# The scan's bias as a float32 tile equal in all partitions, added in evictions instead of by matmuls

## What was changed

The bias becomes `bias`, a [128, 1024] float32 tile with the same row in every partition. VectorE adds it while it moves the banks to `RHSs` (now half the size). The `b` step's ones-matrix gives the sum in all 128 rows, in two banks, and VectorE adds each to `bias`. ScalarE has all evictions to `Gsb`. For owned segments GpSimd makes `tbias = (bias + vrow) * ga` and adds it to the rows of x in `x2b` before VectorE adds the gated output. The bias matmuls in `kw`, `kw1` and `qw` are gone.

```diff
@@ schedule
+            fill[4] += [("xb", NPRE), ("xb", NPRE + 1)]
-            out += [("v", s + 1, 0, 0)] + grad[0] + [("g", s, 1), ("v", s + 1, 0, 1)] + grad[1]
+            out += [("v", s + 1, 0, 0), ("v", s + 1, 0, 1)] + grad[0] + [("g", s, 1), ("v", s + 1, 0, 2)] + grad[1]
...
-                out += [("b", s)]
+                out += [("b", s)] + ([("tb", s + 1)] if own(s + 1) else [])
...
                 out += [(("l2a", "l2b", "l2c")[(dt - late) % 3], 2 * s + (dt - late) // 3)]
+                if out[-1][0] == "l2c":
+                    out += [("xb", out[-1][1] + 2)]
@@ tensor_prog
 kw     -  if et == DT - 1:
        -      t.matmul(R[jh][:, 0:512], half_rows(jh), bb[:, :], start=False, stop=False)
 kw1    -  for jh in range(2 * i):
        -      t.matmul(R[2 + jh][:, 0:512], half_rows(jh), bb[:, :], start=False, stop=False)
 qw     -  t.matmul(b[:, 0:512], ap(s_ident, jh, [[P, P], [0, P]]), bb[:, :], start=False, stop=False)
 b      -  m = t.matmul(b[0:2, 0:512], col_half[:, 1 - jh:3 - jh],
        +  m = t.matmul(b[:, 0:512], square(ones_q),
 vrow   -  m = t.matmul(b[0:1, 0:512], sa_b[:, dt:dt + 1],
        +  m = t.matmul(b[:, 0:512], ap(sa_b, dt, [[DT, P], [0, P]]),
@@ scalar_prog
-                        for jh in range(2 if own(s) else 1):
-                            s_.wait_ge(S["p_rhs"], AT["p_rhs", step] - 1 + jh)
-                            o = cc * D + jh * 512
-                            s_.copy(RHSs[:, o:o + 512], R[2 * cc + jh][:, 0:512]).then_inc(S[f"e_rhs{jh}"], 1)
                     elif kind == "g":
-                        for jh in range(2 if own(s) else 1):
+                        for jh in range(2):
-                    elif kind == "b":
-                        after(s_, "v_b", *step)
-                        s_.copy(bb[0:2, :], b_f32[:, :]).then_inc(S["a_b"], 1)
@@ vector_prog
+                        for jh in range(2):
+                            v.wait_ge(S["p_rhs"], AT["p_rhs", step] - 1 + jh)
+                            v.tensor_add(RHSs[:, jh * 512:(jh + 1) * 512], bias[:, jh * 512:(jh + 1) * 512],
+                                         R[2 * cc + jh][:, 0:512]).then_inc(S[f"e_rhs{jh}"], 1)
                     elif kind == "b":
-                        v.tensor_add(b_f32[:, :], b_f32[:, :], A[BANK[step, 0]][0:2, 0:512]).then_inc(S["v_b"], 1)
+                        for jh in range(2):
+                            v.wait_ge(S["p_b"], AT["p_b", step] - 1 + jh)
+                            half = bias[:, jh * 512:(jh + 1) * 512]
+                            v.tensor_add(half, half, A[BANK[step, jh]][:, 0:512]).then_inc(S["v_b"], 1)
@@ gpsimd_prog
+                    if step[0] == "tb":
...
+                        own_.then(g.tensor_add(tbias[:, :], bias[:, :], vrow[:, :]))
+                        own_.wait()
+                        g.tensor_mul(tbias[:, :], tbias[:, :], ga_bc[:, :]).then_inc(S["g_tb"], 1)
+                    if step[0] == "xb":
...
+                        g.wait_ge(ld_xe[c % 2], 16 * ((c - NPRE) // 2 + 1))
+                        g.tensor_add(x2, x2, tbias[:, :]).then_inc(S["g_xb"], 1)
@@ start
-            s_.dma_start(b_f32[:, :], ap(d_b0, 0, [[512, 2], [1, 512]])).then_inc(ld_cb0, 16)
+            s_.dma_start(bias[:, :], ap(d_b0, 0, [[0, P], [1, D]])).then_inc(ld_b0, 16)
```

More of the change, by code:

```diff
@@ L95, in build_schedule @@
             out += [("q", 0, et)] + (row(0, 5 + et // 2) if et in (0, 2, 4) else [])
-        out += [("bc", row_, jh) for row_ in (2, 5) for jh in range(2)] + [("xe",)]
+        out += [("bc", row_, jh) for row_ in (2, 5) for jh in range(2)] + [("xe",), ("tb", 0), ("xb", 0), ("xb", 1)]
     for s in range(NS):
@@ L168, in build_schedule @@
             fill[5] += [("xe",)]
+        if NPRE and s == NPRE // 2 - 1:
+            fill[4] += [("xb", NPRE), ("xb", NPRE + 1)]
         if own(s):
@@ L189, in build_schedule @@
                 out += [("v", s + 1, 0, dt // 2)]
-            elif not own(s) and dt < 2:
-                out += [("v", s + 1, 0, 2 + dt)]
+            elif not own(s) and dt == 0:
+                out += [("v", s + 1, 0, 3)]
             out += fill[dt]
@@ L195, in build_schedule @@
                 out += [(("l2a", "l2b", "l2c")[(dt - late) % 3], 2 * s + (dt - late) // 3)]
+                if out[-1][0] == "l2c":
+                    out += [("xb", out[-1][1] + 2)]
             out += [("wc", s, dt)]
         if own(0) and s == 0:
-            out += [("l2c", 1)]
+            out += [("l2c", 1), ("xb", 3)]
         out += [("v", s + 1, 1, i) for i in range(4)]
@@ L220, in signals @@
         "kt": ["p_kt", "a_kt"], "sc": ["p_rhs", "p_rhs", "e_rhs0", "e_rhs1"], "g": ["p_g", "p_g", "e_G0", "e_G1"],
-        "o": ["p_o", "p_o", "v_o", "v_o", "v_x2"], "b": ["p_b", "v_b", "a_b"],
+        "o": ["p_o", "p_o", "v_o", "v_o", "v_x2"], "b": ["p_b", "p_b", "v_b", "v_b"],
+        "tb": ["g_tb"], "xb": ["g_xb"],
         "u": ["p_u", "p_u"], "wa": ["v_W", "v_W"], "wc": ["a_W"], "l2a": ["v_var2", "a_rstd2"], "l2b": [], "l2c": ["v_h2"],
         "ht": ["p_ht", "a_ht"], "er": ["p_er", "v_er", "v_nmx", "a_ex", "v_mk"], "es": ["p_es", "v_es", "v_slot"],
-        "bc": ["p_bc", "v_bc"], "vrow": ["p_vr", "p_vr", "a_vr", "a_vr", "v_thV"], "qcol": ["p_qc", "v_qc"], "qs": ["v_thQ"],
+        "bc": ["p_bc", "v_bc"], "vrow": ["p_vr", "p_vr", "a_vr", "a_vr", "v_thV", "v_vr", "v_vr"], "qcol": ["p_qc", "v_qc"], "qs": ["v_thQ"],
         "colc": ["p_col", "v_col", "v_thK"], "cols": ["p_col", "v_col", "p_kc", "v_kc"],
@@ L258, in place_banks @@
         elif kind == "vrow":
-            uses = [[("a_vr", 1)], [("a_vr", 2)]]
+            uses = [[("v_vr", 1)], [("v_vr", 2)]]
         elif kind == "b":
-            uses = [[("v_b", AT["v_b", step])]]
+            uses = [[("v_b", AT["v_b", step] - 1)], [("v_b", AT["v_b", step])]]
         else:
@@ L329, in build_program @@
         ld_role = sem("ld_role")
-        ld_const, ld_cb0, ld_vb = (sem(n) for n in ("ld_const", "ld_cb0", "ld_vb"))
+        ld_const, ld_c, ld_b0 = (sem(n) for n in ("ld_const", "ld_c", "ld_b0"))
         ld_wm = [sem(f"ld_wm{i}") for i in range(MODS)]
@@ L414, in build_program @@
             Gsb = TA("Gsb", [P, 2 * D], BF16)
-            RHSs = TA("RHSs", [P, 2 * D], BF16)
-            BXW = 15 * P
+            RHSs = TA("RHSs", [P, D], BF16)
+            tbias = TA("tbias", [P, D], BF16)
+            BXW = 11 * P
             BX = TA("BX", [P, BXW], BF16)
@@ L425, in build_program @@
             s_mut1 = TA("s_mut1", [P, P], BF16)
-            ones_f = TA("ones_f", [P, P], F32)
-            ones_q = TA("ones_q", [P, P], BF16)
+            ones_f = TA("ones_f", [P, 1], F32)
+            ones_q = TA("ones_q", [P, 1], BF16)
             ga_bc = TA("ga_bc", [P, D], F32)
@@ L447, in build_program @@
             h2stg = TA("h2stg", [P, 2 * D], BF16)
[L448 to L451, removed]
+            bias = TA("bias", [P, D], F32)
+            vrow = TA("vrow", [P, D], BF16)
             lnt = TA("lnt", [P, 16], F32)
@@ L603, in bx0, with square @@
             def bx0(s):
-                return 3 * P + (s % 3) * 4 * P
+                return 3 * P + (s % 2) * 4 * P
+            def square(column, rows=P):
+                return ap(column, 0, [[1, rows], [0, P]])
             def block_cols(j, kind):
@@ L633, in tensor_prog @@
                     kind, arg = step[0], step[1:]
-                    if step in (("k", 0, 0), ("v", 0, 0, 0), ("kw", 0, 0), ("q", NPRE // 4, 0), ("es", NPRE // 2)):
+                    if step in (("k", 0, 0), ("v", 0, 0, 0), ("q", NPRE // 4, 0), ("es", NPRE // 2)):
                         {"k": lambda: t.wait_ge(S["v_thK"], 1), "v": lambda: t.wait_ge(S["v_thV"], 1),
-                         "kw": lambda: t.wait_ge(ld_vb, 32), "q": lambda: t.wait_ge(S["v_thQ"], DT),
-                         "es": lambda: t.wait_ge(a_init, 2)}[kind]()
+                         "q": lambda: t.wait_ge(S["v_thQ"], DT),
+                         "es": lambda: t.wait_ge(a_init, 1)}[kind]()
                     if kind == "x":
@@ L786, in tensor_prog @@
                             t.wait_ge(a_W0, et + 1)
[L787 to L790, removed]
                         for jh in range(2):
-                            if et == DT - 1:
-                                t.matmul(R[jh][:, 0:512], half_rows(jh), bb[:, :], start=False, stop=False)
                             m = t.matmul(R[jh][:, 0:512], kblk(Kft[j % 2], et, c0),
@@ L805, in tensor_prog @@
                                          Wbf[:, et * D + jh * 512:et * D + (jh + 1) * 512], start=False, stop=False)
-                        for jh in range(2 * i):
-                            t.matmul(R[2 + jh][:, 0:512], half_rows(jh), bb[:, :], start=False, stop=False)
                     elif kind == "g":
@@ L838, in tensor_prog @@
                                          start=(et == 0), stop=False)
-                            t.matmul(b[:, 0:512], ap(s_ident, jh, [[P, P], [0, P]]), bb[:, :], start=False, stop=False)
```

(67 more changed lines are left out.)

17 lines of the change are left out of this document (4 added, 13 removed).

## The program it belongs to

```python
K, V, Q = x_mod @ theta_K.T, x_mod @ theta_V.T, x_mod @ theta_Q.T
def step(carry, kvq):                 # one token after another, 4096 per sequence
    W, b = carry
    k, v, q = kvq
    g = 2.0 / d_h * (W @ k + b - v)
    W = W - LR * jnp.outer(g, k)
    b = b - LR * g
    return (W, b), W @ q + b
x = x + ga * scan(step, (W0, b0), (K, V, Q))
h = layernorm(x) * (1 + cb) + sb
x = x + gb * mixture_of_experts(h)    # 8 experts, top 2, and a shared one
```

## Baseline

| what | value |
|---|---|
| time, median of 3 runs | 1508.83 us (1506.24 to 1512.15) |
| the profiled execution: span of its slowest core (core 7) | 1504.4 us |
| spans of cores 0 to 7 in it | 1485.1, 1498.7, 1491.5, 1491.7, 1501.9, 1494.3, 1486.0, 1504.4 us |
| busy on core 7: TensorE, VectorE, ScalarE, GpSimd | 1395.0, 725.1, 485.4, 302.1 us |
| core 7, 200 to 300 us: TensorE, VectorE | 96.57, 61.23 of 100 us |
| core 4, 400 to 500 us: TensorE, VectorE | 96.07, 58.29 of 100 us |
| ScalarE, copy of a bank 128x512 to RHSs | 588 ns |
| VectorE, add of 128x512 float32 to WT | 677 ns |
| GpSimd, add of 128x1024 float32 | 2354 to 2573 ns |
| load of 512 KB to x2b in the owned segments, issue to landing | 4.2 us |

### Its profile

The page is one execution under the profiler, slowest core; times in us unless marked ns, Lnnn a source line. Parts: engine busy times, 40 slices in busy tenths (PEclk is TensorE's granted clock), DMA queues, the critical chain, the costliest instruction groups (busy, mean ns, idle before and its releaser), DMA issues.

```text
span 1504.4 us, 22841 instructions; the slowest of 8 cores (1485.1 to 1504.4 us)
## 1 busy us (share of the span) xinstructions
PE 1395.0 (93%) x7825; PEld 693.7 (46%) x7825; DVE 725.1 (48%) x1264; ACT 485.4 (32%) x784; POOL 302.1 (20%) x212
## 2 busy tenths in 40 slices
PE   1678999999999999999998899999999997999998
PEld 0333444444464554554554444644444443444445
DVE  4437555747464656657546524432222221222687
ACT  2145444545455435535434321112222221211110
POOL 0018876674400001011011110000000000000230
PEclk9989999999999999999999999999999998999999
DMA  9884355531020123122455469699999999973883
GB/s 227 215 184 140 113 154 128 168 117 46 21 71 1 43 71 99 57 95 89 85 133 162 112 137 235 152 219 181 218 199 212 206 174 230 229 161 101 332 293 127
DMA packets 80936, 223.21 MB, mean 148 GB/s; under 512 B 7462, under 2 KB 7590, under 8 KB 79784
## 3 DMA queue, kind: packets, MB, share of 16 engines
q0 software_dynamic: 47440, 112.75, 38.1%
q1 hardware_dynamic: 26898, 89.67, 17.7%
q10 hardware_dynamic: 6470, 19.15, 4.4%
HBM read 241.49 MB, written 57.67 MB: 199 GB/s over the span
## 4 chain that ended last, share of the span: by engine, by line
PE 83%; DVE 7%; issue 4%; DMA 3%; ACT 1%; another core or an unknown queue 1%; POOL 0%; DVEq 0%; ACTq 0%; POOLq 0%; SPq 0%
PE prep L713 9%; PE u L974 9%; PE gate L943 7%; PE up L943 7%; PE u L872 6%; PE gate L940 5%; PE up L940 5%; PE prep L974 4%; PE up L778 4%; PE up L804 4%; PE gate L778 4%; PE gate L794 3%; PE prep L730 2%; PE gate L837 2%; DVE WT L1352 2%
## 5 line engine op out<-in xcount | busy, mean ns | idle before, releaser
L1477 DVE TENSOR_TENSOR act<-up,sgb 128x512 bf16<-128x512 f32 (+1 forms) x128 | 84.1, 658 | 291.1 <-PE up L943 185.7
L1131 ACT ACTIVATE sgb<-gate 128x512 bf16<-128x512 f32 (+1 forms) x128 | 72.9, 570 | 427.5 <-PE gate L943 217.8
L1352 DVE TENSOR_TENSOR WT<-WT,u 128x512 f32<-128x512 f32 x240 | 153.1, 678 | 39.6 <-PE u L872 38.7
L872 PE MATMUL u<-Gsb,Ktk 128*128 128x512 bf16 x480 | 126.5, 379 | 15.8 <-DVE WT L1352 15.3
L1100 ACT CAST Wbf<-WT 128x1024 bf16<-128x1024 f32 x120 | 124.8, 1041 | 4.6 <-DVE WT L1352 4.5
L1666 POOL DMA_INDIRECT hx<-h2m,sl x28 | 29.9, 1069 | 402.7 <-DVE sl L1460 397.0
L713 PE MATMUL prep<-hft,s_thK 128*128 128x512 bf16 x448 | 105.0, 379 | 1.4 <-ACT hft L1040 1.4
L1611 POOL TENSOR_SCALAR x2b<-x2b,silc 128x1024 f32<-128x1024 f32 x28 | 79.8, 2849 | 26.5 <-DMA x2b<-wmod 25.3
L794 PE MATMUL gate<-Wbf,Kft 128*128 128x512 bf16 x256 | 79.1, 383 | 0.0
L974 PE MATMUL u<-w0d,act 128*128 128x512 bf16 x328 | 75.4, 379 | 0.0
L872 PEld LDWEIGHTS u<-Gsb,Ktk 128*128 128x128 bf16 x480 | 42.2, 97 | 70.7 <-issue 38.3
(11 more groups left out here) (262 smaller groups left out, 2270.9 us busy)
## 6 DMA issues: line engine op xcount, KB each, us to landing
x2b<-wmod POOLq DMA_DIRECT2D x32, 512.0 KB, 5.3
yx<-ring SPq DMA_DIRECT2D x32, 512.0 KB, 8.0
xb<-x SPq DMA_DIRECT2D x18, 512.0 KB, 4.5
wmb<-wmod SPq DMA_DIRECT2D x16, 512.0 KB, 15.5
hx<-zero ACTq DMA_DIRECT2D x4, 2048.0 KB, 14.7
pair<-gw POOLq DMA_DIRECT2D x4, 2048.0 KB, 34.3
w1u<-uw POOLq DMA_DIRECT2D x4, 2048.0 KB, 50.2
w1d<-dw POOLq DMA_DIRECT2D x4, 2048.0 KB, 60.2
```

Of the source, the lines that this page charges most:

```text
L872: m = t.matmul(U[jh][:, 0:512], Ktk[s % 2][:, cc * D + dt * P:cc * D + (dt + 1) * P], Gsb[:, cc * D + jh * 512:cc * D + (jh + 1) * 512], s ...
L1352: v.tensor_add(w, w, U[jh][:, 0:512]).then_inc(S["v_W"], 1)
L1477: v.tensor_mul(act[k % 2][:, fj * ACW:fj * ACW + COLS[k]], R[2 + n % 2][:, 0:COLS[k]], sgb[n % 2][:, 0:COLS[k]]).then_inc(v_act, 1)
```

## A guess before measuring

The prediction took TensorE to bound the scan. Savings of 19.8 us (core 7) and 15.5 us (even core), less VectorE and ScalarE costs, were to gain about 10 us on the slowest core: 1498 us, range 1489 to 1509.

## On the chip

Slower: a run takes 1.4% more time than it did.

The changed kernel takes 1528.06 us (median), the kernel before took 1506.24 us in the runs taken beside it. The ratio is 1.0143, 95% interval 1.0111 to 1.0175: the change makes the kernel 1.4% slower. In some executions of any of these kernels the cores of a die ran at a lower granted clock and took longer; medians are over all runs, while ratios, intervals and averages by core leave those executions out. The loss is not the same on all cores. The first view is the spans of the profiled execution of the changed kernel.

The account below looks back on a forecast made before the run.

Parts of the forecast that it names:

- What leaves TensorE is worth nearly its full time: Scan: bias matmuls gone from kw, kw1 and qw save 19.8 us on core 7, 15.5 us on an even core.
- the two evictions to Gsb: Both Gsb halves come from ScalarE in turn, 1.2 us against 0.86 us of v matmuls; cost some 1.5 us in all.
- The evictions to RHSs on VectorE are covered: Four copies, 0.68 us a half, fall where VectorE idles in owned segments; 1.7 us of kw1 or v matmuls covers them.
- The bias update costs 0.7 to 1 us per owned segment: One 0.67 us VectorE add becomes two, holding both prep banks: about 6 us on core 7, 8 on an even core.
- GpSimd is nearly idle there and only slows some xn: Owned segments: GpSimd gets four operations of about 2.5 us each, claimed only to slow some xn.
- the way to the other side: GpSimd awaits x2b's reload, adds before h2m scatters; VectorE held 3 us per owned segment: even cores near 1517 us. Slower: 0.11.
- The sum: Net of savings and costs: core 7 -12 us, core 4 -5 to -8 us, slowest core gains about 10 us.

## Review

### Why the kernel became slower, and where the prediction failed

The prediction was 1498 us, 0.7% faster, with 1509 as the upper bound; measured were 1528 us, 1.4% slower. The main cause of the measured outcome is that VectorE, which walks its list in order, now comes too late to operations for which TensorE stands still. Two parts of the change bring that about. One is that the sum for the bias writes both prep banks of PSUM, so that TensorE waits once per segment until VectorE adds them. Two banks for this sum in the kernel before, and nothing else, took 1528.34 us against 1507.26, a ratio of 1.0129 (1.0094 to 1.0163). The other is the new work on GpSimd: while one of its operations on whole tiles runs, VectorE operations that read two SBUF tiles wait for its end. With the sum in two steps of one bank each and without the new GpSimd operations, the kernel took 1497.64 us, 0.9941 of before; with either part left alone it took 1518.96 us (the two banks) and 1518.27 us (GpSimd). Which part is the larger can't be told from that. Over half of what the even cores lost lies before their output of segment 2, and there only part of the mechanism is known (see the end of this section).

**What leaves TensorE is worth nearly its full time: this held for most of it in the steady part of the scan, and not in the odd cores' first nine segments.** 72 matmuls at 0.215 us gave 15.5 us as the saving of an even core, 92 gave 19.8 us for an odd one. With both parts taken out the even cores are 9.6 us faster over the runs, the odd ones 8.7 us. Six segments of the scan, from the output of segment 2 to that of segment 8, then take 321.8 us on every even core. In the kernel before it was 329.0 us on three of them and 334.0 on core 4, so 7.2 us are saved on the three where 6 x 8 x 0.215 = 10.3 us were expected. The odd cores lose the gain in the segments that they don't own: core 7 comes to its first output 1.2 us later than before, though 36 matmuls, 7.7 us, are gone by then, and from its first output to its last it saves 10.6 of 12.0 us. That rest was not isolated; the prediction had allowed 1.5 us for the two evictions to Gsb that now follow each other on ScalarE.

**The evictions to RHSs on VectorE are covered: nothing speaks against it.** With them, and with the two parts taken out, the even cores are faster than before.

**The bias update costs 0.7 to 1 us per owned segment: this step failed.** The prediction saw that the sum would hold both prep banks and still priced only the second add of VectorE. The right price is the time from the end of the matmuls of the sum to the end of VectorE's add, which is where VectorE stands in its queue at that moment, less the little that TensorE has to do before it needs a bank. The trace of the kernel before had the sign of it: VectorE went from one operation to the next without a pause just there. On core 4 of the changed kernel six such waits between 320 and 690 us sum to 15.8 us, 2.6 us each. The largest, of 3.3 us, was followed by five microseconds at 1.2 GHz, which cost another 2.6 us. It was also wrong to charge this to owned segments alone: core 7 has ten such waits, 14.7 us, over its 16 segments. One bank per step, in two steps, took these waits away (1.2 us are left on core 4) and the time to 1518.27 us.

**GpSimd is nearly idle there and only slows some xn: this failed too.** Its idle time is no measure for what its work costs, since VectorE pays. An add of 16 elements took 2.04 us beside a GpSimd operation of 2.14 us, and 0.18 us elsewhere. In the kernel with the sum in two steps, the GpSimd operations cut to one column, with every wait kept, gave 1499.82 us; at full width and with nobody waiting they gave 1519.30 us. In the six segments from the output of segment 2 on, the even cores took 321.9 and 339.4 us, and 321.8 us without the operations: there it is the operations themselves, not the waits on their results. The Trainium skill, page "SBUF — State Buffer", section "SBUF: two separate sides", says that VectorE and GpSimd share a pair of ports as an exclusive lock that the first to start holds for the whole instruction, and that a VectorE operation with two SBUF inputs needs it when the GpSimd operation reads SBUF, as does one in a two-port performance mode. The traces agree: all but one kind of the operations that stretched read two SBUF tiles, and the adds into WT, with one operand in PSUM, kept 678 to 679 ns. The other kind is a cast with one SBUF input, which took 1.81 us once beside a GpSimd operation; whether it ran in such a mode, no run here shows. How much VectorE pays depends on what stands beside GpSimd. In the changed kernel itself GpSimd's part of the six segments was only 4.4 us (344.7 against 340.3 us), and in the kernel with the sum in two steps 16.4 us, also because that edit moved the first GpSimd operations one step later, onto other VectorE operations. The two were not separated.

**GpSimd's waits and the order of its scatters, the way to the other side (1517 us for the even cores): the side was right, the mechanism not shown.** The even cores came to 1521.7 us on average, but in the six segments the waits alone cost 0.1 us. Over the runs the kernel that has the waits without the work is 5.6 us faster than before on the even cores and the one without both 9.6 us, measured on two chips, and what lies between is before the output of segment 2. That the forecast for this case is close to the measured time is luck.

**The sum.** The terms as given, 15.5 us less 8, 1.5 and 2, leave 4 us for an even core and not the 5 to 8 of the forecast, and 3 us more in each of nine segments would have put core 4 at 1521 to 1525 us, not 1517. These slips are small beside the term for the bias update and the missing one for GpSimd.

**The sizes can't be added.** Without GpSimd's operations the time falls by 9 us, without the two banks by 10 us, without both by 30 us. Both make TensorE wait for the same late VectorE, so it is likely that removing one leaves part of its time to the other; the moved GpSimd operations are a second reason, and the runs don't part the two.

What stays open is the start of an even core, its first two segments up to the output of segment 2, where 17.1 of the 30.7 us were lost. Loads of x to the tile xb land there in 9 to 10 us instead of 5 to 6, and VectorE waits 17 to 22 us for them instead of 10 to 11. On core 0 of the changed kernel one wait of TensorE for the two banks then took 12.6 us. It happens beside the zeroing of hx (2560 KB, 20 to 26 us from issue to landing) and the store of x2b. On cores 0 and 4 it showed in the changed kernel, with the sum in two steps, with the GpSimd operations one column wide and with nobody waiting for them; with the two banks but without the GpSimd operations it showed on core 0 alone; and it showed neither in the kernel before nor with both parts taken out. What sets it off was not tried.

### What to carry to other kernels

A step that takes both buffers of a pair leaves the next step no slack: price it by how late the engine that frees it stands in its queue when the buffer is filled, not by how long its operation takes. When work is moved to an idle GpSimd, list the VectorE operations that will run beside it and read two SBUF tiles, for each of them may wait out a whole GpSimd operation. A move of one step in the schedule changes which they are. And when a change that was to remove work makes the kernel slower, undo the suspects together as well as one by one: here each was worth 0.6 to 0.8% and the pair 2%.

### What the hardware showed that was not expected

- An add of 128x16 float32 with both operands in SBUF took 2.04 us when a GpSimd operation of 2.14 us had begun shortly before, and 0.18 us otherwise. The other way round it holds as well: the GpSimd add that began while VectorE was in h2m took 2.98 us instead of 2.13. A cast of 128x4 on VectorE with one operand took 1.81 us beside one on core 4 of the changed kernel, where the five before it took 0.17 us.
- A wait of 2.2 us on core 7 left TensorE's clock at 2.4 GHz (granted 1.00, eight matmuls in 1.89 us); one of 3.3 us on core 4 was followed by 1.2 GHz for about five microseconds. But a wait of 2.2 us on core 4, in the changed kernel without the new GpSimd operations, was followed by eight matmuls in 2.96 us at a granted clock of 0.61, so the length of the wait alone doesn't decide it.
